# An attention layer with a gated ffn: another order of the weight streams, ffn projected a block ahead, and products of the identity before the first tile

## The diff under test

Six parts. All eight loads of Wq are issued before the statistics of tiles 2 and 3, and the first waits for the identity instead of the first x tile. The weights come in the order q, k, ffn, v, o instead of q, k, v, ffn, o; the ffn of block 0 is now a stream too. The ffn of block 1 and q of block 2 run one unit after each chunk of Wv, for which q gets a third buffer; the low-rank and gate steps of block 0 go in among the chunks of Wk. From then on the ffn of a block (F) and its first gate product (t1) run a block ahead, and the fills of the blocks begin with Q. Eight x tiles instead of six stand ahead of the first residual tile in the ring of loads. And 60 products of the 128x128 identity with itself, into a bank that nothing reads, run ahead of the first transpose.

```diff
@@ block_steps
+    at[-1] += [("t1", b + 1), ("s", g, 0)]
+    if b <= 2:
+        at[0] += [("nt", g - 1)]
     at[0] += [("s", g, 1), ("kt", g)]
...
+    at[5] += [("no", g)]
+    at[7] += [("nt", g), ("s", h, 0)]
+    at[8] += [("s", h, 1), ("kt", h), ("y", g)]
+    at[9] += [("qkv", h), ("sv", h), ("kvm", h), ("ost", h), ("kvd", h + 1)]
...
@@ make_steps
     s = [("ld", WQ, 0), ("ld", WQ, 1), ("xst", 0), ("ld", WQ, 2), ("xst", 1), ("xn", 0), ("xt", 0),
-         ("ld", WQ, 3), ("xn", 1), ("xt", 1)]
-
-    s += [("st", WQ, 0, 0), ("st", WQ, 1, 0), ("xst", 2), ("ld", WQ, 4), ("xn", 2),
-          ("st", WQ, 2, 0), ("xst", 3), ("ld", WQ, 5), ("xt", 2), ("st", WQ, 3, 0), ("xn", 3),
-          ("st", WQ, 4, 0), ("xt", 3), ("ld", WQ, 6), ("ld", WQ, 7)]
-    s += [("ld", w, k) for w in (WK, WV) for k in range(8)] + [("small",)]
...
+         ("ld", WQ, 3), ("xn", 1), ("xt", 1)] + [("ld", WQ, k) for k in range(4, 8)]
+
+    s += [("st", WQ, 0, 0), ("st", WQ, 1, 0), ("xst", 2), ("xn", 2), ("small",), ("xst", 3), ("xn", 3)]
+    s += [("ld", w, k) for w in (WK, WF, WV) for k in range(8)]
...
     for u in range(4):
-        s += [("K", 1, u), ("st", WV, 2 * u, 0), ("st", WV, 2 * u + 1, 0)]
...
+        s += [("K", 1, u), ("st", WF, 2 * u, 0), ("st", WF, 2 * u + 1, 0)]
+    s += [("xst", 4), ("xst", 5), ("xn", 4), ("xn", 5)]
+    for k, u in enumerate(four("F", 1) + four("Q", 2)):
+        s += [u, ("st", WV, k, 0)]
+        if k == 2:
+            s += [("xt", 4), ("xt", 5)]
+    s += [("ld", WO, k) for k in range(6)] + [("qh", 0), ("kvd", 0), ("qh", 1), ("ld", WO, 6),
+                                              ("ld", WO, 7)]
...
-    s += block_steps(1, four("F", 0) + four("F", 1) + four("O", 0) + four("K", 2) + four("V", 2))
-    for b in range(2, NB - 2):
-        s += block_steps(b, four("O", b - 1) + four("F", b) + four("Q", b + 1) + four("K", b + 1)
...
+    s += block_steps(1, four("V", 2) + four("O", 0) + four("F", 2))
+    for b in range(2, NB - 3):
+        s += block_steps(b, four("Q", b + 1) + four("O", b - 1) + four("K", b + 1) + four("F", b + 1)
                          + four("V", b + 1))
...
+    for b in range(NB - 3, NB - 1):
+        s += block_steps(b, four("Q", b + 1) + four("O", b - 1) + four("K", b + 1) + four("V", b + 1))
...
@@ build
-    QT = [mk(f"QT{i}", [128, 2048], BF16) for i in range(2)]
+    QT = [mk(f"QT{i}", [128, 2048], BF16) for i in range(3)]
...
-    LOADS = [("x", t) for t in range(6)]
+    LOADS = [("x", t) for t in range(8)]
...
-    WLOADS = [(w, k) for w in (WQ, WK, WV, WF, WO) for k in range(8)]
+    WLOADS = [(w, k) for w in (WQ, WK, WF, WV, WO) for k in range(8)]
...
@@ sp_program
-                if e[1] in (2, 3, 4):
-                    sp.wait_ge(s_w[{2: (WQ, 0), 3: (WQ, 2), 4: (WV, 3)}[e[1]]], 16)
+                if e[1] in (3, 4, 6):
+                    sp.wait_ge(s_w[{3: (WQ, 0), 4: (WF, 4), 6: (WV, 7)}[e[1]]], 16)
...
@@ act_program
+        def ffn_out(b, u, psum, st):
+            if b >= 2:
+                act.wait_ge(*EMPTIED[("O", b - 2, u)])
+            if b == 0 and u == 0:
+                act.wait_ge(s_cols, 16)
+            for i in range(2):
+                oc = 2 * u + i
+                ins = act.activation(out=G[b % 2][:, oc * 256:(oc + 1) * 256],
+                                     in_=psum[:, i * 256:(i + 1) * 256],
+                                     func=AF.Silu, bias=COLS[:, oc:oc + 1])
+            ins.then_inc(s_ua, 1)
...
@@ pe_program
                 if t == 0:
+
                     pe.wait_ge(s_id, 16)
+                    for i in range(60):
+                        pe.matmul(PO[:, 512:640], IDB[:], IDB[:], start=True, stop=True)
...
@@ pool_program
                 if n == 0:
-                    pool.wait_ge(*loaded(("x", 0)))
+                    pool.wait_ge(s_id, 16)
```

More of the change, by code:

```diff
@@ L83, in block_steps @@
     at = {i: [] for i in range(-1, n)}
-    after_o = max(fill.index(("O", b - 1, 3)), 7)
-    after_f = fill.index(("F", b, 3)) if ("F", b, 3) in fill else 0
-    at[-1] += ([("t1", b)] if b >= 2 else []) + [("s", g, 0)]
+    at[-1] += [("t1", b + 1), ("s", g, 0)]
+    if b <= 2:
+        at[0] += [("nt", g - 1)]
     at[0] += [("s", g, 1), ("kt", g)]
-    if b == 1:
-        at[1] += [("nt", 1)]
+    if b <= 2:
+        at[1] += [("y", g - 1)]
+        at[2] += [("qkv", g), ("sv", g), ("kvm", g), ("ost", g), ("kvd", g + 1)]
         at[3] += [("gd", b, 0)]
@@ L93, in block_steps @@
         at[1] += [("gd", b, 0)]
-        at[3] += [("gd", b, 1)]
-    at[2] += [("qkv", g), ("sv", g), ("kvm", g), ("ost", g), ("kvd", g + 1)]
-    if b == 1:
[L97 to L113, removed]
+        at[2] += [("qkv", g), ("sv", g), ("kvm", g), ("ost", g), ("kvd", g + 1), ("gd", b, 1)]
+    at[5] += [("no", g)]
+    at[7] += [("nt", g), ("s", h, 0)]
+    at[8] += [("s", h, 1), ("kt", h), ("y", g)]
+    at[9] += [("qkv", h), ("sv", h), ("kvm", h), ("ost", h), ("kvd", h + 1)]
+    if b <= 2:
+        at[3] += [("xst", t), ("xst", t + 1)]
+        at[4] += [("xn", t), ("xn", t + 1)]
+    if t < NTILE:
+        at[6] += [("xt", t)]
+        at[9 if b <= 2 else 8] += [("xt", t + 1)]
+    if b >= 2 and t + 2 < NTILE:
+        at[n - 2] += [("xst", t + 2), ("xst", t + 3)]
+        at[n - 1] += [("xn", t + 2), ("xn", t + 3)]
+    if b == 1:
+        at[n - 1] += [("no", h)]
+    else:
+        at[n - 6 if n == 20 else 11] += [("no", h)]
+        at[n - 4] += [("nt", h)]
+        at[n - 2] += [("y", h)]
+    at[n - 1] += [("qh", g + 2), ("qh", h + 2)]
     s = list(at[-1])
@@ L127, in make_steps @@
     s = [("ld", WQ, 0), ("ld", WQ, 1), ("xst", 0), ("ld", WQ, 2), ("xst", 1), ("xn", 0), ("xt", 0),
-         ("ld", WQ, 3), ("xn", 1), ("xt", 1)]
-    s += [("st", WQ, 0, 0), ("st", WQ, 1, 0), ("xst", 2), ("ld", WQ, 4), ("xn", 2),
-          ("st", WQ, 2, 0), ("xst", 3), ("ld", WQ, 5), ("xt", 2), ("st", WQ, 3, 0), ("xn", 3),
-          ("st", WQ, 4, 0), ("xt", 3), ("ld", WQ, 6), ("ld", WQ, 7)]
-    s += [("ld", w, k) for w in (WK, WV) for k in range(8)] + [("small",)]
-    s += [("ld", WF, k) for k in range(2)]
@@ L135, in make_steps @@
[L135 to L139, removed]
-    for u in range(4):
-        s += [("K", 1, u), ("st", WV, 2 * u, 0), ("st", WV, 2 * u + 1, 0)]
-    s += [("qh", 0), ("kvd", 0), ("qh", 1)] + [("ld", WF, k) for k in range(2, 4)]
-    s += [("s", 0, 0), ("V", 1, 0), ("s", 0, 1), ("kt", 0), ("V", 1, 1), ("qkv", 0),
-          ("sv", 0), ("kvm", 0), ("ost", 0), ("kvd", 1)] + [("ld", WF, k) for k in range(4, 8)]
@@ L153, in make_steps @@
-    for b in range(2, NB - 2):
-        s += block_steps(b, four("O", b - 1) + four("F", b) + four("Q", b + 1) + four("K", b + 1)
+         ("ld", WQ, 3), ("xn", 1), ("xt", 1)] + [("ld", WQ, k) for k in range(4, 8)]
+    s += [("st", WQ, 0, 0), ("st", WQ, 1, 0), ("xst", 2), ("xn", 2), ("small",), ("xst", 3), ("xn", 3)]
+    s += [("ld", w, k) for w in (WK, WF, WV) for k in range(8)]
+    s += [("st", WQ, 2, 0), ("xt", 2), ("st", WQ, 3, 0), ("xt", 3), ("st", WQ, 4, 0), ("st", WQ, 0, 1),
+          ("st", WQ, 1, 1), ("st", WQ, 5, 0), ("st", WQ, 2, 1), ("st", WQ, 6, 0), ("st", WQ, 3, 1),
+          ("st", WQ, 4, 1), ("st", WQ, 7, 0), ("st", WQ, 5, 1), ("st", WQ, 6, 1), ("st", WQ, 7, 1)]
@@ new lines, in make_steps @@
+    s += [("st", WK, 0, 0), ("st", WK, 1, 0), ("lp",), ("st", WK, 2, 0), ("lu", 0), ("lu", 1),
+          ("st", WK, 3, 0), ("t1", 0), ("st", WK, 4, 0), ("t1", 1), ("st", WK, 5, 0), ("gd", 0, 0),
+          ("st", WK, 6, 0), ("gd", 0, 1), ("st", WK, 7, 0)]
+    for u in range(4):
+        s += [("K", 1, u), ("st", WF, 2 * u, 0), ("st", WF, 2 * u + 1, 0)]
[4 more added lines that the diff above has]
+            s += [("xt", 4), ("xt", 5)]
@@ L155, in make_steps @@
+    s += [("ld", WO, k) for k in range(6)] + [("qh", 0), ("kvd", 0), ("qh", 1), ("ld", WO, 6),
+                                              ("ld", WO, 7)]
+    s += [("s", 0, 0), ("V", 1, 0), ("s", 0, 1), ("kt", 0), ("V", 1, 1), ("qkv", 0),
[4 rows of a table added]
+    s += block_steps(1, four("V", 2) + four("O", 0) + four("F", 2))
+    for b in range(2, NB - 3):
+        s += block_steps(b, four("Q", b + 1) + four("O", b - 1) + four("K", b + 1) + four("F", b + 1)
                          + four("V", b + 1))
-    b = NB - 2
@@ L157, in make_steps @@
-    s += block_steps(b, four("O", b - 1) + four("Q", b + 1) + four("K", b + 1) + four("V", b + 1))
+    for b in range(NB - 3, NB - 1):
+        s += block_steps(b, four("Q", b + 1) + four("O", b - 1) + four("K", b + 1) + four("V", b + 1))
     b = NB - 1
     g, h = 2 * b, 2 * b + 1
-    s += [("t1", b), ("s", g, 0), ("F", b - 1, 0), ("s", g, 1), ("kt", g), ("F", b - 1, 1),
+    s += [("s", g, 0), ("F", b - 1, 0), ("s", g, 1), ("kt", g), ("F", b - 1, 1),
           ("gd", b, 0), ("qkv", g), ("sv", g), ("kvm", g), ("ost", g), ("F", b - 1, 2), ("gd", b, 1),
@@ L246, in build @@
     assert cur <= 229344, f"sbuf over budget: {cur}"
-    DAUXB = mk("DAUXB", [100, 1024], BF16, at=off["YT"])
```

(48 more changed lines are left out.)

## The program it belongs to

```python
def reference(x, Wq, Wk, Wv, Wo, gamma, beta, Wg1, Wg2, W, b, lora_down, lora_up, down_aux, up_aux):
    xn = layernorm(x)
    q, k, v = silu(xn @ Wq), silu(xn @ Wk), silu(xn @ Wv)      # 16 heads of 64
    o = lightning_attn(q, k, v)       # chunks of 128 rows, decayed state kv between them
    o = layernorm(o) * gamma + beta
    s = (o * sigmoid(xn @ Wg1 @ Wg2)) @ Wo
    delta = up_aux @ (lora_up @ (lora_down @ down_aux))
    g = silu(xn @ W.T + b + xn @ delta.T)
    return x + s * g
```

## The kernel as it stood

| | before |
|---|---|
| median of 3 runs (lowest to highest) | 421.49 us (420.88 to 422.67) |
| the profiled execution | 422.9 us; span of its slowest core 421.4 us |
| spans of the 8 cores | 410.5 to 421.4 us |
| TensorE products, busy | 370.9 us, 88% |
| TensorE weight loads, busy | 283.8 us, 67% |
| VectorE / ScalarE / GpSimd, busy | 169.2 / 189.2 / 151.2 us |

### One profiled run, no edit

The page is one execution under the profiler, slowest core; times in us unless marked ns, Lnnn a source line. Parts: engine busy times, 40 slices in busy tenths (PEclk is TensorE's granted clock), DMA queues, the critical chain, the costliest instruction groups (busy, mean ns, idle before and its releaser), DMA issues.

```text
span 421.4 us, 10452 instructions; the slowest of 8 cores (410.5 to 421.4 us)
## 1 busy us (share of the span) xinstructions
PE 370.9 (88%) x3954; PEld 283.8 (67%) x3954; DVE 169.2 (40%) x226; ACT 189.2 (45%) x381; POOL 151.2 (36%) x197
## 2 busy tenths in 40 slices
PE   0649988778879989899989998999989999998995
PEld 0437754456748847787668856886778768856885
DVE  3130001740461676184434726183425044505534
ACT  1111323338434571557326662646346733554371
POOL 3252365446142283316150704234240505060322
PEclk9968999959989999999999999999999999999999
DMA  5949999599800541530045001610044001100023
GB/s 109 194 51 146 179 216 200 87 160 291 143 2 10 151 143 51 157 97 0 2 124 180 2 2 55 210 41 1 7 153 145 0 2 51 54 0 2 17 87 101
DMA packets 17216, 38.12 MB, mean 90 GB/s; under 512 B 3322, under 2 KB 5626, under 8 KB 17168
## 3 DMA queue, kind: packets, MB, share of 16 engines
q1 hardware_dynamic: 9600, 26.39, 19.8%
q0 software_dynamic: 7568, 11.06, 17.5%
HBM read 40.12 MB, written 8.39 MB: 115 GB/s over the span
## 4 chain that ended last, share of the span: by engine, by line
PE 64%; DMA 17%; DVE 8%; issue 5%; ACT 4%; POOL 1%; DVEq 0%; SPq 0%; ACTq 0%; POOLq 0%
PE pr L760 39%; PE pr L771 8%; DMA WV<-wv 6%; PE pr L635 5%; DMA RING<-x 4%; DMA WK<-wk 3%; DMA WQ<-wq 3%; DMA y<-RING 2%; PE po L829 2%; PE ps L801 2%; ACT ON L613 2%; PE pr L843 1%; PE pr L644 1%; PE pr L784 1%; PE po L817 1%
## 5 line engine op out<-in xcount | busy, mean ns | idle before, releaser
L477 DVE TENSOR_TENSOR SAB<-ps,MASKT 128x1024 bf16<-128x1024 f32 x32 | 39.1, 1222 | 119.1 <-PE ps L801 119.1
L928 POOL TENSOR_TENSOR RING<-RING,SG 128x512 f32<-128x512 f32 x28 | 35.5, 1267 | 80.9 <-DVE SG L516 80.9
L760 PE MATMUL pr<-XNT,WF 128*128 128x256 bf16 x512 | 61.0, 277 | 0.0
L760 PEld LDWEIGHTS pr<-XNT,WF 128*128 128x128 bf16 x512 | 49.0, 99 | 9.8 <-issue 3.8
L760 PE MATMUL pr<-YT,WO 128*128 128x256 bf16 x448 | 53.1, 273 | 1.8 <-DVE YT L504 1.8
L760 PE MATMUL pr<-XNT,WK 128*128 128x256 bf16 x448 | 52.5, 273 | 0.0
L624 ACT ACTIVATE UN<-pr,HALF 128x128 bf16<-128x128 bf16 x128 | 46.5, 474 | 10.7 <-PE pr L635 10.7
L771 PE MATMUL pr<-WV,XNT 128*128 128x512 bf16 x224 | 50.3, 379 | 0.0
L892 POOL TENSOR_SCALAR VEO<-MVO 128x1 f32<-128x1 f32 x16 | 4.4, 274 | 121.5 <-DVE MVO L438 121.5
L760 PEld LDWEIGHTS pr<-YT,WO 128*128 128x128 bf16 x448 | 42.2, 98 | 8.3 <-issue 3.0
L760 PE MATMUL pr<-XNT,WQ 128*128 128x256 bf16 x384 | 46.2, 278 | 1.3 <-ACT XNT L545 1.3
(11 more groups left out here) (94 smaller groups left out, 474.3 us busy)
## 6 DMA issues: line engine op xcount, KB each, us to landing
RING<-x SPq DMA_DIRECT2D x16, 512.0 KB, 5.0
RING<-xt SPq DMA_DIRECT2D x16, 512.0 KB, 6.2
y<-RING SPq DMA_DIRECT2D x14, 512.0 KB, 2.7
WQ<-wq POOLq DMA_DIRECT2D x8, 256.0 KB, 5.9
WK<-wk POOLq DMA_DIRECT2D x8, 256.0 KB, 10.9
WV<-wv POOLq DMA_DIRECT2D x8, 256.0 KB, 12.0
WF<-wt POOLq DMA_DIRECT2D x8, 256.0 KB, 9.9
WO<-wo POOLq DMA_DIRECT2D x8, 256.0 KB, 8.8
```

The source lines that it names most:

```text
L477: dve.tensor_tensor(out=SAB[:, w * 1024:(w + 1) * 1024], in0=PS[:], in1=MASKT[:, w * 1024:(w + 1) * 1024], op=ALU.mult).then_inc(s_mk, 1)
L760: mm = pe.matmul(bank(st)[:, j * 256:(j + 1) * 256], WS[w][:, k * 1024 + oc * 128:k * 1024 + (oc + 1) * 128], src[:, k * 256:(k + 1) * 256 ...
L928: pool.tensor_tensor(out=acc, in0=acc, in1=SG[n % 2][:], op=ALU.add).then_inc(s_res, 1)
```

## Timing with the edit

The edit saved 6.5% of the run time.

The changed kernel takes 394.3 us, median of 4 runs (393.11 to 395.72), against 421.74 us for the kernel before, timed beside it: a ratio of 0.935, interval 0.931 to 0.939, 27.4 us faster. That is 0.7 us under the low end of the range. The slowest core's span fell from 421.4 to 391.5 us, and the cores drew together: 386.6 to 391.5 us instead of 410.5 to 421.4.

A forecast was written before the change was run, and what follows sets the result against it. Weight loads and TensorE's waits around them were taken to bound the first 130 us. o0 ending at 128.4 us with 14.2 us already done, against 133.5, gave 19.3 us; about 17.5 kept, so 404 us, 80% between 395 and 415.

The forecast's parts named there:

- the low end of the range: Whole kernel: predicted 404 us, 80% between 395 and 415 us; the low end is 395 us.
- The later blocks were counted as nothing: After the first 130 us: TensorE taken as nearly always busy, with no gain put there.
- Asking for Wq earlier was given 6.8 us: Load queues, 20 to 30 us: issuing Wq ahead of the row statistics removes up to 6.8 us of unused time.
- The end of Wv at 79.4 us: Load phase: Wv's end moves from 68.4 us, less 6.8 for earlier Wq, plus 17.8 for Wf ahead, to 79.4 us.
- The 35.6 us of the chain that were taken for two weights: Chain from 32.75 to 68.39 us: WK and then WV hold the end, about 17.8 us each.
- The end of o of block 0 at 128.4 us: After Wv's end at 79.4 us: 28.4 us of four projections and 20.6 us remaining put o0's end at 128.4 us.
- 20.6 us for attention, gates and waits: Wv's end to o0's end: 29.6 us of attention, gates and idling before, less about 9 us idle and slow.
- The point of comparison, 133.5 us before: Kernel before: o of block 0 taken to end at 133.5 us, after five projections from 68.4 us.
- The products of the identity cost nothing: Start of the kernel: the 60 identity products lie before the first tile lands and cost nothing.
- 19.3 us were worked out: At o0's end: 133.5 us before against 128.4 less 14.2 us for k2 and v2 already done, worth 19.3 us.
- The 1.8 us kept back for moved waits: Final gain: about 17.5 us kept of 19.3 us, as some waits will move rather than vanish.
- The way it could have ended slower: Wq chunks hold back the first x tile, Wv lands near 100 us, later blocks wait on attention: about 425 us; slower 0.06.

## Review

### Why the prediction was right in direction and too small

**The main cause.** Most of the gain was made in the load phase, up to about 130 us. The new order of the steps there took away nearly all of TensorE's waiting, 18.0 us from 30 to 130 us before and 2.3 us after on the slowest cores, and with it most of the half clock behind the waits. The changed start with the old order put back in the later blocks (the ffn still a block ahead) took 402.6 us, 21.3 us less than before; the new order of the later blocks alone, with the old start, took 416.0 us, 8.0 us less. The two together come to 29.3 us where 27.4 were measured, which agrees within their intervals of some 2 us each. What part of the new start carries how much was tested for two parts only, the earlier asking for Wq and the two projections between the chunks of Wv. By the waits that are gone, on all eight cores, more came from two others: 4.4 us for the gates' tanh (the gate steps of block 0 now run among the chunks of Wk) and 4.2 us for the normalized rows of tiles 4 and 5 (now computed earlier). That is read from the traces; no run shows it.

**The later blocks were counted as nothing: the step that failed.** The prediction called TensorE nearly always busy behind 130 us, which it was, and put no gain there; yet the new order of the later blocks alone, in the kernel before, was worth 8.0 us. In each of blocks 2 to 5 of the kernel before TensorE waited 1.1 to 1.4 us, 4.7 us in all, for VectorE to empty a bank of o for the ffn units right behind it, and once 1.82 us for the attention output. Two such lines of the kernel before:

```profile
159.03 1.91 PE L760 MATMUL pr<-YT,WO 128*128 128x256 bf16 x16 [1.82 <-DVE YT L504]
...
216.69 0.39 PE L644 MATMUL pr<-D,U 32*128 32x256 bf16 x4 [1.44 <-DVE SG L516]
```

With q ahead of o and k between o and the ffn these waits are gone from these blocks; from 130 us to the end TensorE waits 14.1 us before and 7.4 us after. How narrow that order is was seen with the ffn moved back behind o in three blocks: 403.2 us, 1.9% more than the changed kernel, by a wait of 2.87 us for ScalarE in two of them and half clock behind it.

**Asking for Wq earlier was given 6.8 us: wrong.** The forecast took the idle load queues between 20 and 30 us for time that would come back. Putting the loads of Wq back where they were left the changed kernel at 394.9 us, and moving them alone in the kernel before gave 0.5%. Behind 26 us loads are no longer on the path: while Wv streams (its chunks used as they land), TensorE computes one unit of ffn or q (1.75 us) and four products of a chunk (0.87 us) in turn, and gets to the last chunk at 88.5 us, though this was issued at 65.9 and landed within 12.5 us of that. An earlier landing only waits longer for TensorE.

**The end of Wv at 79.4 us: wrong as a point on TensorE's path.** As a landing time it is near the mark (78.4 us at the latest, by the same two numbers), by luck, as both terms were too large. The last chunk of Wk was issued at 37.3 instead of 41.8 us, 4.5 us earlier and not 6.8; the last of Wv followed 28.6 us later instead of 14.6, so a weight more costs 14.0 us and not 17.8. (The 35.6 us of the chain that were taken for two weights are the asking for 12 chunks, 23.65 us, and the landing of the last, 11.99.) On TensorE's path the point lies later: it had 22.6 us of work from the start of this stretch at 66.7 us (14.2 of them the ffn of block 1 and q of block 2) and ended the stream at 89.3 us. The prediction counted these two projections as done by 79.4 us, and they weren't. That they stand between the chunks is still worth something: with both moved behind the stream the kernel took 398.95 us, 0.8% more.

**The end of o of block 0 at 128.4 us: right in size, by two errors.** It ended at 129.8 us. The stream ended 10 us later than forecast, and the rest up to this point took 40.5 us instead of the 49.0 it was given. The step had kept 20.6 us for attention, gates and waits beside four projections of 28.4 us; 12.1 us were needed. TensorE's waiting between the end of Wv and the end of o fell by 10.5 us (11.7 before, 1.2 after; the forecast took off 7.4), and the forecast left out the slow clock of 80 to 100 us in the kernel before: granted 0.69 from 80 to 90, 0.80 from 90 to 100. The two stretches, before and after:

```profile
68.40:137.40 69.00, 57.28 (x609) 0.90 0.60 121
```

```profile
89.35:129.80 40.45, 39.26 (x452) 1.00 0.29 79
```

The low-rank and gate steps of block 0 and the transposes of tiles 4 and 5 also left this stretch for an earlier one; how much that makes of the rest was not taken apart. Over the whole span 23.3 us of the 29.9 between the two profiles are waiting, and 6.6 us are shorter busy time, which fits the half clock behind the waits (busy time 370.9 before; 369.9 after, of which 5.56 are products of the identity).

**The point of comparison, 133.5 us before: misread.** The chain's piece of 64 products that ends there was taken for o of block 0. By the instructions of the kernel before it is the last two units of the ffn of block 1 and the first two of o; o ended at 137.4 us (start us, us, instruction):

```profile
126.32 3.67 PE L760 MATMUL pr<-XNT,WF 128*128 128x256 bf16 x32
129.82 3.66 PE L760 MATMUL pr<-YT,WO 128*128 128x256 bf16 x32
133.32 0.61 PE L635 MATMUL pr<-IDB,XN 128*128 128x128 bf16 x8
133.76 3.66 PE L760 MATMUL pr<-YT,WO 128*128 128x256 bf16 x32
```

That is 3.9 us that the forecast gave away. One piece of the chain can join neighbours of the same source line that belong to different tensors.

**The products of the identity cost nothing: right.** Without them the kernel took 395.9 us, ratio 0.936 against 0.935.

**Put together.** 19.3 us were worked out; 3.9 us for the misread point, less 1.4 us for the later o, and 8.0 us for the later blocks make 29.8, against 29.9 between the profiled spans. That it fits this closely is luck, as the 8.0 us alone are known to some 2 us and the medians lie 27.4 us apart; but the two missed terms, 3.9 and 8.0 us, are what took the measured time below the range. The 1.8 us kept back for moved waits were not needed.

**The way it could have ended slower, Wq's chunks holding the first x tile back:** not seen. The first tile's transposes start at 11.22 us in the kernel after and at 11.21 us in the kernel before.

What stays open: which part of the new start carries how much beyond the 0.8% for the ffn of block 1 and q of block 2 and some 0.5% for the earlier Wq. The ffn as third weight, the earlier statistics of tiles 4 and 5 and the gates among the chunks of Wk were not tried apart.

### What to carry to other kernels

While weights stream in, look for work that needs only what has landed, put it between the chunks, and bring forward the small steps that TensorE will wait for: the whole new start was worth some 21 us here, while asking for the first weight earlier was worth nothing beside it. Where TensorE is already 98% busy (175.66 of 180 us here), read the few waits of each block all the same; a neighbour that needs a bank which another engine is still emptying costs a microsecond or more per block, and an exchange of two projections in the list removes it. A forecast that moves work needs the point on the busy engine's own path, not the time at which data land.

### What the runs showed of the hardware that was not expected

The 60 products brought the first tile up to speed on some cores only, and bought no time. In the kernel after they take 5.56 us on the slowest core, 93 ns each; TensorE then waits 2.42 us, and the eight transposes behind the wait take 1.01 us:

```profile
3.24 5.56 PE L670 MATMUL po<-IDB 128*128 128x128 bf16 x60 [3.24 <-DMA IDB<-identb]
11.22 1.01 PE L648 MATMUL pr<-IDB,XN 128*128 128x128 bf16 x8 [2.42 <-DVE XN L463]
```

On six of the eight cores of the same execution they take 0.61 us, here on core 4; but the second tile's, 1.7 us later, take 1.01 us again on four of the six:

```profile
11.30 0.61 PE L648 MATMUL pr<-IDB,XN 128*128 128x128 bf16 x8 [1.63 <-DVE XN L463]
```

Without the products the first tile's transposes take 1.01 us on every core. On the slowest core eight take 0.61 us only at 20.65 us, after 5 us of unbroken products:

```profile
11.59 1.01 PE L648 MATMUL pr<-IDB,XN 128*128 128x128 bf16 x8 [11.59 <-DVE XN L463]
...
20.65 0.61 PE L648 MATMUL pr<-IDB,XN 128*128 128x128 bf16 x8
```

On the slowest cores the granted clock of 10 to 20 us reads 0.55 with the products (1.2 GHz for most of it) and 1.00 without, although the pace is the same (four products of 256 columns take 1.06 us in both): ahead of TensorE's first change of clock the record shows 1.00 for what the durations show as half speed. The Trainium skill, "TensorE: Matmul & The Clock Gate", section "What's actually happening", says that "the default state is throttled, and activity releases the throttle"; the durations of this case agree, the granted clock's row ahead of the first change does not. The Trainium skill's same page, section "HAM oscillation — how this bites in real kernels", tells how waits between bursts send the array back to its low clock; with the ffn moved back behind o, a wait of 2.87 us was followed by a granted clock of 0.50, and a unit of 16 products took 3.42 us instead of 1.92.
